# Row one-hots of an edge pass move from VectorE to ScalarE, with other lookaheads

### Which function is being tuned?

```python
k, v = x @ Wk + bk, x @ Wv + bv
alpha = jnp.sum(q[dst] * k[src], axis=-1) / jnp.sqrt(jnp.float32(C))   # 4 heads of 64
amax = jax.ops.segment_max(alpha, dst, num_segments=N)
a = jnp.exp(alpha - amax[dst])
denom = jax.ops.segment_sum(a, dst, num_segments=N) + 1e-16
wv = jax.ops.segment_sum(a[:, :, None] * v[src], dst, num_segments=N)
out = wv / denom[:, :, None]
```

### What was edited?

ScalarE makes the row one-hots, as |row - p| and then relu(1 - that), two half groups ahead into three buffers; VectorE made them with one compare, one half group ahead into two buffers. ScalarE makes the one-hots of the sums for half group i - 6 in step i, where it made those of i - 7; in every fourth step they come behind the exponentials. In the stages before, some semaphores are merged into others with the same meaning.

```diff
-        ohT = [mid(f"ohT{b}", [P, HG * P], F32) for b in range(2)]
+        ohT = [mid(f"ohT{b}", [P, HG * P], F32) for b in range(3)]
...
             def sum_keys(j, cj):
                 kv = kvh(cj)
+                act.wait_ge(sem("alpha_made"), j + 1)
...
+            def row_one_hots(i, c, m):
+                t = ohT[c % 3][:, :]
+                act.wait_ge(sem(f"relq_in{c % 4}"), m * (U // 4 * 16) + (c // 4 * 16 + 16))
+                if not isinstance(i, int) or i >= 3:
+                    act.wait_ge(sem("qg_ps"), i - 2)
+                act.activation(t, relq[c % 4][:, :], ACT.Abs, bias=iota_p[:, 0:1], scale=-1.0).then_inc(sem("rows_far"), 1)
+                act.wait_ge(sem("rows_far"), i + 1)
+                act.activation(t, t, ACT.Relu, bias=1.0, scale=-1.0).then_inc(sem("ohT_made"), 1)
...
             def step(i, c, m):
                 known = isinstance(i, int)
-                if not known or 0 <= i - LAG < NHF:
-                    sum_keys(i - LAG, (c - LAG) % U)
+                if not known or i + 2 < NHF:
+                    row_one_hots(i + 2, (c + 2) % U, m + (c + 2) // U)
+                keys = not known or 0 <= i - (LAG - 1) < NHF
+                if keys and c % CH != 2:
+                    sum_keys(i - (LAG - 1), (c - LAG + 1) % U)
...
                     act.activation(segD[:, :], segD[:, :], ACT.Exp).then_inc(sem("ex_made"), 1)
+                if keys and c % CH == 2:
+                    sum_keys(i - (LAG - 1), (c - LAG + 1) % U)
                 g, p = dense(c, m)
...
             act.wait_ge(sem("acc_zero"), 1)
+            for c in range(2):
+                row_one_hots(c, c, 0)
             mix_turned(0, TG)
...
-                    last = pe.matmul(ps[:, 2048 + D * g:2048 + D * (g + 1)], ohT[c % 2][:, g * P:(g + 1) * P], nodes[:, ds(win[g] * AC + HG * AC, D)], start=True, stop=True)
+                    last = pe.matmul(ps[:, 2048 + D * g:2048 + D * (g + 1)], ohT[c % 3][:, g * P:(g + 1) * P], nodes[:, ds(win[g] * AC + HG * AC, D)], start=True, stop=True)
...
-            def row_one_hots(i, c, m):
-                dve.wait_ge(sem(f"relq_in{c % 4}"), m * (U // 4 * 16) + (c // 4 * 16 + 16))
-                if not isinstance(i, int) or i >= 2:
-                    dve.wait_ge(sem("qg_ps"), i - 1)
-                dve.tensor_scalar(ohT[c % 2][:, :], relq[c % 4][:, :], iota_p[:, 0:1], None, ALU.is_equal).then_inc(sem("ohT_made"), 1)
-
...
-                if not known or i + 1 < NHF:
-                    row_one_hots(i + 1, (c + 1) % U, m + (c + 1) // U)
                 if not known or i < NHF:
                     products(i, c, m)
                     scores(i, c, k(0))
...
             dve.wait_ge(sem("acc_zero"), 4)
-            row_one_hots(0, 0, 0)
```

More of the change, by code:

```diff
@@ L75, in gps_layer_kernel @@
     assert NW % 7 == 0 and NW == NG * TG + 1 and NE == 8 and NG2 % 2 == 0 and NHF % CH == 0 and KP % CH == 0 and U % PIECES == 0
-    assert TURNS * U // PIECES == NG and (NG + 1) * PIECES + SHIFT < NHF and CS * H <= P
+    assert U % 3 == 0 and TURNS * U // PIECES == NG and (NG + 1) * PIECES + SHIFT < NHF and CS * H <= P
     HI = HT // (2 * G)
@@ L490, in _ @@
             idx_load(1, 1)
-            sp.wait_ge(sem("att_used"), 1)
+            sp.wait_ge(sem("att_sb"), 8)
             for i in range(4):
@@ L703, in _ @@
             pool.sem_inc(sem("edges_sorted"), 1)
-            pool.wait_ge(sem("tcol_made"), 1)
+            pool.wait_ge(sem("slots_made"), 2)
             for b in range(NB):
@@ L711, in _ @@
             pool.wait_ge(sem("ends_sb"), 2)
-            pool.wait_ge(sem("tcol_made"), 2)
+            pool.wait_ge(sem("slots_made"), 3)
             pool.wait_ge(sem("pen_out"), 16)
@@ L749, in gather @@
                 if isinstance(i, int) and i == 6:
-                    pool.wait_ge(sem("att_used"), 1)
+                    pool.wait_ge(sem("att_sb"), 8)
                 if not isinstance(i, int) or i >= KP:
@@ L975, in _ @@
                     tally(it * 2 + b, b)
-            pe.wait_ge(sem("cmp_made"), 1)
+            pe.wait_ge(sem("slots_made"), 1)
             for b in range(NB):
@@ L984, in _ @@
             pe.wait_ge(sem("tables_made"), 1)
-            pe.wait_ge(sem("tcol_made"), 2)
+            pe.wait_ge(sem("slots_made"), 3)
             turn(relR, 0).then_inc(sem("early_ps"), 1)
@@ L1354, in _ @@
             dve.wait_ge(sem("early_ps"), 2)
-            dve.tensor_copy(twice(keyC), ps[:, 6 * 512:6 * 512 + HT].unsqueeze(2).broadcast_to([P, HT, 2])).then_inc(sem("hist_cols"), 1)
+            link(dve.tensor_copy(twice(keyC), ps[:, 6 * 512:6 * 512 + HT].unsqueeze(2).broadcast_to([P, HT, 2])))
             dve.wait_ge(sem("iotas"), 7)
-            dve.wait_ge(sem("hist_cols"), 1)
             link(dve.tensor_copy(iota_b, iota8_i.rearrange("p (n g) -> p n g", g=G)[:, :, 0]))
@@ L1399, in _ @@
                     link(ins)
-            ins.then_inc(sem("cmp_made"), 1)
+            ins.then_inc(sem("slots_made"), 1)
             dve.wait_ge(sem("std"), 1)
@@ L1404, in _ @@
             link(dve.tensor_copy(tcol[:, 0:NB], bank(0, 0, NB)))
-            dve.tensor_copy(tcol_u[:, 0:NB], tcol[:, 0:NB]).then_inc(sem("tcol_made"), 1)
+            dve.tensor_copy(tcol_u[:, 0:NB], tcol[:, 0:NB]).then_inc(sem("slots_made"), 1)
             link(dve.tensor_tensor(wcol[:, 0:NB], icol[:, 0:NB], tcol[:, 0:NB], ALU.subtract))
@@ L1409, in _ @@
             for h in range(2):
-                dve.tensor_tensor(cmp[0:1, h * w2:(h + 1) * w2], iota_s[0:1, h * w2:(h + 1) * w2], bank(1 + h, 0, w2)[0:1, :], ALU.subtract).then_inc(sem("t_row"), 1)
-            dve.wait_ge(sem("t_row"), 2)
+                ins = dve.tensor_tensor(cmp[0:1, h * w2:(h + 1) * w2], iota_s[0:1, h * w2:(h + 1) * w2], bank(1 + h, 0, w2)[0:1, :], ALU.subtract)
+            link(ins)
             link(dve.tensor_scalar(wrow[:, :], cmp[0:1, :], float(NW - 1), None, ALU.min))
-            dve.sem_inc(sem("tcol_made"), 1)
+            dve.sem_inc(sem("slots_made"), 1)
             with dve.Fori(0, NW // 7) as it:
@@ L1541, in _ @@
             dve.wait_ge(sem("att_sb"), 7)
-            dve.sem_inc(sem("att_used"), 1)
+            dve.sem_inc(sem("att_sb"), 1)
             def chained(name, base):
```

### What did one profiled run look like?

How to read it: one execution, slowest core, us unless ns; L and a number is a source line. 1 busy time by engine, 2 the same in 40 slices (tenths; PEclk the granted TensorE clock), 3 DMA queues, 4 the chain that set the end, 5 groups by cost and what they waited for, 6 DMA issues and landing times. The chain is left out here.

```text
span 2954.1 us, 50204 instructions
## 1 busy us (share of the span) xinstructions
PE 2532.6 (86%) x15455; PEld 2134.4 (72%) x15455; DVE 2240.7 (76%) x4419; ACT 1492.5 (51%) x3081; POOL 985.8 (33%) x891
## 2 busy tenths in 40 slices
PE   2186999378989889898898988857999999999999
PEld 1165444267767677677776777647999999999999
DVE  4899333279899999998999999856667766776775
ACT  0020100036556556565565665545666666666665
POOL 0140000636666666666666676600000000000000
PEclk7599999589999999999999999988999999999999
DMA  5020333636666666666666666630000000000000
GB/s 159 22 97 0 100 125 121 208 108 194 191 198 193 201 194 191 201 193 200 193 193 201 194 202 190 191 115 12 15 11 14 11 14 14 14 14 14 14 13 10
DMA packets 189956, 335.52 MB, mean 114 GB/s; under 512 B 31457, under 2 KB 129009, under 8 KB 189767
## 3 DMA queue, kind: packets, MB, share of 16 engines
q0 software_dynamic: 67104, 219.09, 24.7%
q1 hardware_dynamic: 116378, 108.11, 12.1%
q10 hardware_dynamic: 6316, 6.40, 0.8%
HBM read 293.81 MB, written 40.48 MB: 113 GB/s over the span
## 5 line engine op out<-in xcount | busy, mean ns | idle before, releaser
L756 POOL DMA_INDIRECT ring<-kv_rows,idx x832 | 931.8, 1120 | 801.1 <-DMA idx<-src_cols 338.8
L1273 PE MATMUL ps<-f_split,e_up 128*128 128x256 f32 (+1 forms) x3200 | 595.6, 286 | 3.8 <-DVEq L1812 1.3
L911 ACT ACTIVATE f_more<-ps,e_rest 128x256 f32<-128x256 f32 (+1 forms) x800 | 402.6, 554 | 277.6 <-PE ps L1273 276.6
L1273 PEld LDWEIGHTS ps<-f_split,e_up 128*128 128x128 f32 x3200 | 498.3, 192 | 17.7 <-issue 8.0
L1160 PE MATMUL ps<-nodes,ohT 128*128 x1664 | 418.0, 396 | 98.4 <-issue 56.2
L1273 PE MATMUL ps<-f_split,e_low 128*128 128x256 f32 (+1 forms) x1600 | 452.9, 283 | 0.0
L1782 DVE TENSOR_TENSOR f_split<-f_more,f_split 128x512 fp32r<-128x512 f32 (+1 forms) x400 | 272.8, 682 | 229.1 <-ACT f_split L916 222.1
L1160 PEld LDWEIGHTS ps<-nodes,ohT 128*128 128x128 f32 x1664 | 325.1, 199 | 167.6 <-issue 120.8
L1171 PE MATMUL ps<-ring 128*128 128x260 f32 x1664 | 440.6, 410 | 0.0
L1171 PEld LDWEIGHTS ps<-ring 128*128 128x128 f32 x1664 | 313.0, 198 | 41.9
L843 ACT ACTIVATE nodes<-ps 128x780 f32 x208 | 170.9, 822 | 312.5 <-PE ps L1171 273.6
(11 more groups left out here) (305 smaller groups left out, 3384.4 us busy)
## 6 DMA issues: line engine op xcount, KB each, us to landing
relq<-rel_rows SPq DMA_DIRECT2D x208, 128.0 KB
ring<-kv_rows,idx POOLq DMA_INDIRECT x832
kv_rows<-work SPq DMA_DIRECT2D x49, 256.0 KB, 2.0
xn_rows<-nodes SPq DMA_DIRECT2D x1, 6272.0 KB, 21.7
sx_rows<-work SPq DMA_DIRECT2D x49, 128.0 KB, 1.8
nodes<-in_x_dram ACTq DMA_DIRECT2D x4, 1536.0 KB
work<-in_x_dram SPq DMA_DIRECT2D x48, 128.0 KB, 2.1
m_xn<-xn_rows SPq DMA_DIRECT2D x24, 256.0 KB
```

The lines of the kernel that those rows point to most:

```text
L756: pool.indirect_dma_start(out=kvh(c)[:, g, 0:2 * D], out_offset=None, in_=kvD, in_offset=bass.IndirectOffsetOnAxis(ap=idx[c // KP][:, s:s ...
L911: ins = act.activation(f_whole[l][:, m * T2 * P:m * T2 * P + n * P], bank(2 * l + e % 2, m * T2 * P, m * T2 * P + n * P), ACT.Relu, bias=e ...
L1273: last = pe.matmul(bank(2 * l + e % 2, m * T2 * P, m * T2 * P + n * P), e_parts[l][w][:, e, i, m * P:(m + 1) * P], src_[a][:, i * T2 * P:i ...
```

### How fast was the old version?

| | |
|---|---|
| time, median of 3 | 2956.83 us (2953.58 to 2961.47) |
| the profiled execution, its own time | 2956.15 us |
| span of the profile | 2954.1 us |
| busy share of the span: PE, DVE, ACT, POOL | 86%, 76%, 51%, 33% |
| mean granted TensorE clock | 0.948 |
| edge pass, first to last use of `ohT` | 541.8 to 1939.3 us |

### What was expected?

VectorE and TensorE in lockstep were taken to bound each step. Per eight steps, 2.6 us of delay less 1.6 us of relief gave +1.0 us, times 26: +26 us, about 2980 us, range 2905 to 3030.

### What happened to the run time?

Run time stayed within half a per cent, up by 0.29%.

The changed kernel takes 2967.05 us (median of 22 runs, 2959.07 to 2976.27) beside 2959.35 us before (22 runs): ratio 1.0029, 95% interval 1.0020 to 1.0037. The forecast was 2980 us; it had the side right and the size three times too large.

A forecast was written before the change was run, and what follows sets the result against it.

The forecast's parts named there:

- The mechanism: At chunk end, ScalarE's weights copy, with hardly any slack, moves from 1420.2 to about 1423.3 behind keys (1.9 us) and one-hots (1.2).
- ScalarE's greater busy share fits: On ScalarE, the added Abs and Relu raise busy time from 3.9 us of a 6.5 us step to 5.1, which fits.
- the price of the delay: At chunk ends, sums begin 1.2 us late in one chunk, 1.4 in the other: 2.6 us lost per eight steps.
- The relief: On VectorE, the removed compare saves 0.52 us in each of three VectorE-bound steps of eight: 1.6 us per eight steps.
- The idea of a limit: In the edge pass, a step ends with the fuller of VectorE and TensorE; about three steps in eight are TensorE's.
- The two terms: Per eight steps: 2.6 us lost to late sums against 1.6 us saved on VectorE, net +1.0 us.
- a third term: ScalarE's new Abs and Relu, about 1.2 us a step: judged to fit by busy time, no cost of their own charged.

### Why was the prediction right in its side and wrong in its size?

**What happened.** The change makes the kernel 0.29% slower (ratio 1.0029, 1.0020 to 1.0037) because of what now stands ahead of the copy of the softmax weights on ScalarE at each chunk's end, a row one-hot of 1.35 us (new work) and a set of keys of 1.9 us (old work in a new place): VectorE then waits 118 us in all before it weighs the values, and what it is relieved of is worth too little to pay for that. With nothing but this copy put back ahead of the two the ratio is 0.9986 instead of 1.0029, so the order costs 13 us, more than the 8.6 us (0.29% of 2959.35) by which the change is slower.

**The mechanism: right as to the order, but not the whole.** The forecast said that the copy would move back by 3.1 us with hardly any slack. From the start of the exponentials to the copy it takes 7.30 us instead of 4.18 in one chunk of two, and 5.63 instead of 3.57 in the other. VectorE waits 3.37 us in one step of eight and 1.31 us in another. (The forecast took the keys at 4 x 0.32 us; its rows give 0.393 us for one, and only the overlap of the four, 1.27 us in the timeline, makes the 1.9 us right.) But it also said that ScalarE's greater busy share fits and charged nothing for it, and the runs show a cost there; it comes under the sum.

**The step that failed: the price of the delay, five times too high.** The forecast let the sums of two steps in eight begin 1.2 and 1.4 us later and charged this in full, 2.6 us per eight steps, 68 us. The delay itself came about so: behind the exponentials the sums begin 1.41 and 0.87 us later than before. But putting the copy back gave only 13 us, and the step with the 1.31 us wait is no shorter with the copy put back (7.70 us both times). What was wrong is to charge a wait in full: it costs only what does not come off the waits behind it. Before the change VectorE waited directly behind the scores for the sums of the step before, 0.79, 0.43 and 0.74 us in the first three steps of every eight; an earlier wait takes these away. The step after the 3.37 us wait is 1.28 us shorter than before, 0.79 of it idle time that is gone and 0.49 busy time. The clearest case is the kernel before with only the keys made earlier: per eight steps VectorE waits 1.5 us more before weighing and 1.45 us less behind the scores, and the kernel is not slower (ratio 0.9987, 0.9977 to 0.9996).

**The relief: twice too high.** The forecast gave three steps of eight their 0.52 us each, 41 us. Leaving the compare out altogether saved 19 us (ratio 0.9936, 0.9919 to 0.9954) of the 108 us that the compares take by their rows. Two things are in that. Back-to-back instructions of VectorE overlap: its busy time fell by 3.0 us per eight steps, 0.38 a step and not 0.52. And 2.6 of the 3.0 us came back as idle time, 1.5 of them behind the scores, where VectorE waits for TensorE's sums. The same holds elsewhere in VectorE's work: 55 us taken off the weighing saved 0.38%, 11 us.

**The idea of a limit: wrong for TensorE.** The forecast sorted the steps into TensorE's and VectorE's by busy time, and called those with most of the dense matmuls TensorE's. But with half of the first dense layer's matmuls left out, which stand in three steps of eight (two of them those with the most dense matmuls), TensorE had 51 us less matmul time between 600 and 1900 us, and the time was as it was (ratio 0.9994, 0.9984 to 1.0004). So these steps were not TensorE's by the number of its matmuls. On VectorE's side the idea came nearer: without the compare three steps of eight keep their relief (0.35 to 0.45 us each), but four others are longer and give most of it back. The Trainium skill ("Perfetto Trace Analysis", Identifying the Most-Contended Engine) says that the most-contended engine is the one with the highest occupancy, TensorE being judged by its share of peak or its weight loads (73% here), and is to be optimized first. Here that was VectorE, with 91%, and the trace agrees as far as relief there was worth more than on TensorE; but only a quarter of it came through (19 of 78 us of busy time).

**The sum, and the luck in it.** The two terms had the right signs and were both too large, +68 us for 13 and -41 us for -19, and the forecast of +26 us met +8.6 us. The two measured terms give -6 us together, so by these two alone the change would have been faster. That the side came out right rests on a third term that the forecast put at nothing: some 15 us that come with ScalarE's work (252 us more busy). With the copy of the weights put ahead the ratio is 0.9986, with the windows' copy ahead too 0.9980, and both are short of the 0.9936 that the kernel reaches when the compare is left out and ScalarE gets nothing. Where these 15 us arise was not settled. They are not a wait of TensorE for the one-hots that ScalarE makes: in steps 40 to 191 each stands ready 4.8 us or more before the query matmuls that read it begin, in the changed kernel and with the copy put ahead, and each set of keys 5.6 us or more before the sums that read it.

**What stays open.** Why VectorE's relief comes back as waits for sums was not isolated. The trace shows sums that others see well after their recorded end. The kernel before, timeline of a step whose number leaves 1 when divided by 8 (modulo 8, for the pattern repeats every eight steps):

```profile
1436.58 2.00 PE L1171 MATMUL ps<-ring 128*128 128x260 f32 x8
...
1438.41 1.89 PE L1160 MATMUL ps<-nodes,ohT 128*128 x8
1439.76 0.15 DVE L1638 COPY carryC<-ps 64x2 f32<-64x2 f32 x1 [0.77 <-PE ps L1171]
1439.86 0.82 ACT L843 ACTIVATE nodes<-ps 128x780 f32 x1 [4.35 <-PE ps L1171]
...
1440.53 0.95 POOL L756 DMA_INDIRECT ring<-kv_rows,idx  x1 [1.67 <-PE ps L1171]
```

The sums' matmuls end at 1438.58 by the record, and VectorE and ScalarE, both idle for them, go on at 1439.76 and 1439.86, 1.2 us later. From the recorded end of the sums to ScalarE's copy that waits for them, the steps that leave 1 modulo 8 have a mean of 1.23 us before, 0.14 us with the change, 0.71 us without the compare, 1.42 us with half of the first dense layer's matmuls left out, and 1.71 us with both; the steps that leave 5 have 0.14 or 0.15 us in each of these kernels. These numbers follow neither the relief of VectorE nor that of TensorE in one direction. The clock is no explanation: the granted clock from 1436 to 1441 us is 1.00, and in the 152 steps from which the means are taken the record has 11 falls to half the clock, where 19 steps are late. The Trainium skill ("Perfetto Trace Analysis", Tensor Engine Instruction) says that the end of a matmul in a profile is an estimate from its size, so the sums may really end later; what would slow them is not seen in any run here.

### What carries over to other kernels?

In a pipeline of in-order engines where VectorE is 91% and TensorE 88% busy, busy time taken off one of them is not time taken off the kernel: here a quarter came through from VectorE and nothing from TensorE's first dense layer, so leave the work out in a test kernel first, to see what a relief is worth before moving it. When work goes to an engine with room, look at what stands behind it in that engine's order; here one copy of 0.21 us, put ahead of 3.25 us of other work, decided whether the change was slower or not. And do not take a new wait in the trace for its cost: it also absorbs waits that stood behind it, and here 107 us less of it gave 13 us.

### What did the runs show of the hardware?

VectorE's instructions in sequence overlap: 0.52 us by each compare's record, 0.38 us by what the busy time fell when it was left out. And a matmul's recorded end can lie 1.2 us ahead of the moment when two idle engines see its result, in some steps of a repeating pattern (1.23 us in the steps that leave 1 modulo 8) and not in others (0.15 us in those that leave 5).
